# All 32 expert blocks beside the far group's fetches, none beside the near group's softmax sums

## What was changed

The split of blocks per pair goes from (2,6) to (0,8). The number of a far block's first slot is 0 instead of 8, and the waits for the weights and for the blocks' stores move to where they still stand ahead of their users.

```
-NCK=NODES//512; MIX=4; NH=NODES//128//2; TMP0=8192; EPI=(2,6); NEAR=4
+NCK=NODES//512; MIX=4; NH=NODES//128//2; TMP0=8192; EPI=(0,8); NEAR=4
...
 def edges_act(act,n,PSB,d,g,VA,VB,fill_done):
-    R=d[f"R{g}"].rearrange("(p c) k -> p c k",p=P); V=(VA,VB)[g]; k=EPI[g]; base=0 if g==0 else NEAR*EPI[0]
+    R=d[f"R{g}"].rearrange("(p c) k -> p c k",p=P); V=(VA,VB)[g]; k=EPI[g]; base=NEAR*EPI[0]*g
...
-        with act.If(V<=i):
-            for q in range(k): experts_act(act,n,PSB,d,base,i,k,q)
+        if k:
+            with act.If(V<=i):
+                for q in range(k): experts_act(act,n,PSB,d,base,i,k,q)
...
     pool.wait_ge(n.fo_st,16)
     ends(0,0,24)
-    pool.wait_ge(n.y_st,16*NCK+1)
     first_end(1)
     ends(0,24,48)
     first_patch(1)
     ends(0,48,NT)
-    pool.wait_ge(n.fo_st,32)
+    pool.wait_ge(n.fo_st,32); pool.wait_ge(n.y_st,16*NCK+1)
     ends(1,0,NT)
...
 def experts_pe(pe,n,PSB,g):
-    if g==0: pe.wait_ge(n.moe_w,112)
-    k=EPI[g]; base=0 if g==0 else NEAR*EPI[0]
+    pe.wait_ge(n.moe_w,112)
+    k=EPI[g]; base=NEAR*EPI[0]*g
...
             for g in range(2):
-                experts_pe(pe,n,PSB,g)
+                if EPI[g]: experts_pe(pe,n,PSB,g)
                 carry_pe(pe,n,PSB,ident,g)
```

## What the kernel has to compute

```
e     = leaky_relu(a_src[src] + a_dst[dst], 0.2)
e_max = segment_max(e, dst);  ee = exp(e - e_max[dst])
alpha = ee / (segment_sum(ee, dst)[dst] + 1e-16)
agg   = segment_sum(h[src] * alpha, dst)          # gives each node's scores, then its top 2 of 4 experts
for ei in range(4):                               # expert work does not depend on the scores
    hh  = gelu(x @ W1[ei] + b1[ei])               # 128 -> 256
    out = out + g[ei] * (hh @ W2[ei] + b2[ei])    # 256 -> 128, weighted by the gate g
```

## Baseline

| what | value |
|---|---|
| time, median of 3 runs | 5181.65 us (5180.68 to 5215.16) |
| profiled execution: own time / span | 5164.73 / 5163.2 us |
| busy PE / DVE / ACT / POOL | 55% / 65% / 29% / 38% of the span |
| mean granted clock | 0.78 |
| chain that ended last, by engine | PE 40%, DVE 29%, DVEq 11%, issue 6%, ACT 5%, DMA 5%, POOL 4% |

### Its profile

The page is one execution under the profiler, slowest core; times in us unless marked ns, Lnnn a source line. Parts: engine busy times, 40 slices in busy tenths (PEclk is TensorE's granted clock), DMA queues, the critical chain, the costliest instruction groups (busy, mean ns, idle before and its releaser), DMA issues.

```text
span 5163.2 us, 85472 instructions
## 1 busy us (share of the span) xinstructions
PE 2859.8 (55%) x31261; PEld 1762.4 (34%) x31264; DVE 3352.1 (65%) x6725; ACT 1502.6 (29%) x3922; POOL 1967.2 (38%) x1949
## 2 busy tenths in 40 slices
PE   0001111288867598876988779977635465661033
PEld 0001111167523476324874247732312222220033
DVE  9999999978677687586775867758433211111088
ACT  0000000066520376302764127641023333330000
POOL 0000000035245154032777776400072577775740
PEclk9997555699876699876998769987567788885566
DMA  4990000111110300002111130000242222222055
GB/s 164 382 381 32 0 0 0 51 30 35 24 31 18 73 19 16 1 1 54 11 22 19 19 45 17 4 1 1 43 98 89 61 67 71 74 69 62 10 182 173
DMA packets 315820, 316.26 MB, mean 61 GB/s; under 512 B 134156, under 2 KB 234200, under 8 KB 306232
## 3 DMA queue, kind: packets, MB, share of 16 engines
q1 hardware_dynamic: 174008, 197.50, 11.7%
q10 hardware_dynamic: 78336, 81.27, 5.4%
q0 software_dynamic: 63104, 32.48, 4.4%
HBM read 110.48 MB, written 208.96 MB: 62 GB/s over the span
## 4 chain that ended last, share of the span: by engine, by line
PE 40%; DVE 29%; DVEq 11%; issue 6%; ACT 5%; DMA 5%; POOL 4%; ACTq 1%; SPq 0%; POOLq 0%
PE PSB L1290 6%; DVE SA_ L1468 5%; PE PSB L1294 4%; PE PSB L384 3%; DVE SA_ L1458 3%; DMA VPAD<-s_TNT 3%; PE PSB L698 2%; PE PSB L368 2%; PE PSB L354 2%; ACT PRX L305 2%; DVE SA_ L602 2%; PE PSB L538 2%; DVEq L1559 2%; PE PSB L680 2%; POOL SA_ L1053 2%
## 5 line engine op out<-in xcount | busy, mean ns | idle before, releaser
L912 POOL DMA_INDIRECT SA_<-s_SK,BLKI x256 | 292.6, 1143 | 1424.7 <-DVE BLKI L1616 1025.9
L1022 POOL DMA_INDIRECT SA_<-s_T,GIX x512 | 509.3, 995 | 162.0 <-issue 154.8
L1043 POOL DMA_INDIRECT SA_<-s_T,GIX x512 | 503.4, 983 | 156.1 <-issue 156.1
L1582 PE MATMUL PSB<-ident,SA_ 128*128 128x128 f32 x448 | 82.0, 365 | 858.3 <-DVE SA_ L1549 596.1
L1290 PE MATMUL PSB<-VPAD,EH 128*128 128x512 f32 x512 | 295.3, 741 | 392.1 <-DMA VPAD<-s_TNT 392.1
L305 ACT ACTIVATE PRX<-PSB,MX 128x144 f32<-128x144 f32 x1024 | 376.2, 380 | 273.0 <-DVE MX L224 272.3
L1011 POOL DMA_INDIRECT s_AEXP<-fill,SIX x256 | 266.4, 1041 | 337.2 <-DVE SA_ L599 240.1
L973 DVE TENSOR_TENSOR SB_<-SA_,SB_ 128x1024 f32<-128x1024 f32 x16 | 19.6, 1226 | 551.4 <-ACT SB_ L990 551.4
L1582 PEld LDWEIGHTS PSB<-ident,SA_ 128*128 128x128 f32 x448 | 76.4, 196 | 863.6 <-DVE SA_ L1549 599.9
L1290 PEld LDWEIGHTS PSB<-VPAD,EH 128*128 128x128 f32 x512 | 120.5, 243 | 565.5 <-DMA VPAD<-s_TNT 417.1
L1490 ACT ACTIVATE SA_<-PSB 128x256 f32<-128x256 f32 x112 | 43.0, 384 | 895.3 <-PE PSB L1582 893.1
(11 more groups left out here) (423 smaller groups left out, 7424.1 us busy)
## 6 DMA issues: line engine op xcount, KB each, us to landing
s_R<-zero SPq DMA_DIRECT2D x384, 256.0 KB, 3.1
s_Y<-VPAD ACTq DMA_DIRECT2D x32, 1024.0 KB
s_AEXP<-zero SPq DMA_DIRECT2D x64, 256.0 KB, 3.1
SA_<-s_T,GIX POOLq DMA_INDIRECT x1024
SB_<-s_Y SPq DMA_DIRECT2D x16, 1024.0 KB, 5.4
SA_<-s_Y SPq DMA_DIRECT2D x16, 1024.0 KB, 5.0
s_R<-XPAD ACTq DMA_DIRECT2D x16, 768.0 KB, 4.2
SA_<-in_x SPq DMA_DIRECT2D x16, 512.0 KB, 9.6
```

The lines of the kernel that those rows point to most:

```text
L912: pool.indirect_dma_start(out=m.SI[:,o*BLK:(o+1)*BLK],out_offset=None,in_=d["SK"],in_offset=IOA(ap=m.BLKI[:,c,t:t+1],axis=0)).then_inc(n.l ...
L1022: pool.indirect_dma_start(out=n.GA[:,s,c,:],out_offset=None,in_=d["T0"],in_offset=IOA(ap=n.GIX[s][:,c:c+1],axis=0)).then_inc(n.gath[s],16)
L1043: pool.indirect_dma_start(out=n.GF[:,s,c,:],out_offset=None,in_=d["T1"],in_offset=IOA(ap=n.GIX[s][:,c:c+1],axis=0)).then_inc(n.gath[s],16)
```

## A guess before measuring

It took ScalarE's program order, expert blocks then one chunk's exponential, to bound the last third. Far blocks add 183 us, near chunks save 115, so 68 us more: 5250 us, range 5222 to 5282; slower by over 1% at 0.80.

## Measured

Slower: a run takes 1.2% more time than it did.

The changed kernel takes 5244.49 us (median of 4, 5225.03 to 5251.45) against 5181.16 us (median of 4, 5158.43 to 5215.16): 63 us more, a ratio of 1.0124 with a 95% interval of 1.009 to 1.0158, which is 47 to 82 us. The profiled execution took 5248.18 us, its span is 5246.6 us.

The account below looks back on a forecast made before the run.

Parts of the forecast that it names:

- Near stage: Last third, eight near chunks: without blocks, periods fall from 31.1 to an estimated 14.3 us, saving 118 us, counted as 115.
- The discount of 3 us for the far group's first fetch: Near chunks: this fetch, still running there, may hold back a few of the 118 us saved, so 115 were counted.
- Far stage: Far chunks, 618 us with 24 blocks, bound by ScalarE's order of blocks and tails: eight more blocks cost 183 us.
- the 22.9: Far chunks: us that each of the eight added blocks was taken to cost, 183 us in all.
- the forecast's sum of 68 us: Whole kernel: 183 us added in the far chunks minus 115 saved in the near ones, giving 5250 us.
- The rival: Far chunks: gap-free fetches bind, added blocks fit idle time, about 5067 us; given little, faster by over 1% at 0.04.
- The carry between the stages: Between near and far chunks: about 30 us, expected to stay.
- the moved wait for the experts' stores: Wait for the stored expert outputs, moved by the change: expected to free nothing.
- load, matmuls and evictions in sequence: One expert block: load, two matmul groups and ScalarE's evictions, 23.1 us in sequence, not hidden under other work.

## Review

### Why the prediction was right, and where its terms were off

**The main cause.** A block beside a near chunk cost less than a block beside a far chunk. Taking the eight blocks out of the near stage gave back 122.4 us, putting them into the far stage cost 187.2 us, and the difference, 64.8 us, is what the 63 us of the medians show. Seven of the near blocks had cost 17.5 us each and the first one nothing, while the eight cost 23.4 us each in the far stage. Each part was measured by itself: with no blocks beside the near chunks and still six beside each far pair, the near stage fell from 217.8 to 95.5 us; with the near blocks left in and eight beside each far pair, the far stage rose from 618.0 to 797.0 us.

**Near stage (forecast 115 to 118 us saved, measured 122.4).** The forecast said that VectorE would be left as the bound, with 14.3 us a chunk, of which an estimated 1.5 us were the wait for the exponential. It came to 95.4 / 7 = 13.6 us a chunk, as that wait is 0.7 us: VectorE's wait for the eight exponentials went from 128.5 to 5.6 us. The discount of 3 us for the far group's first fetch, which runs at the same time, had no row behind it and was not needed. The saving is seven periods of 31.1 - 13.6 = 17.5 us, less than a far block's 23 us, as part of a near block ran beside VectorE's own work: the 6.1 us that VectorE needs ahead of an exponential (3850.27 to 3856.41 in the changed kernel) stand in the chain now, and had run beside the block before. The eighth block cost nothing: it ran before the first chunk's data were there. In the kernel before, ScalarE issued that block's store at 3770.4 us and then waited 25.4 us for VectorE.

**Far stage (forecast 183 us more, measured 187.2).** The forecast multiplied eight blocks by 22.9 us, as blocks and chunk tails were one serial chain in ScalarE's program order. They cost 23.4 us each. The chain is right; the size is in part luck. No row shows the 22.9: the one block that the forecast read lasted 23.1 us and is among the longest of the kernel before, where two loads inside a chunk start 20.2 to 23.1 us apart, 22.0 in the mean. And two misses cancel in part in the forecast's sum of 68 us: the near stage saved 7.4 us more than the 115 that it counted, the far stage cost 4.2 us more. Nothing of the added blocks was hidden. VectorE's waits in the far stage, for the exponentials (L973) and for the fetched rows (L964), before:

```profile
L973 DVE TENSOR_TENSOR SB_<-SA_,SB_ 128x1024 f32<-128x1024 f32 x8 | 9.8, 1226 | 422.9 <-ACT SB_ L990 422.9
L964 DVE TENSOR_TENSOR XPAD<-SA_ 128x256 f32<-128x256 f32 x8 | 3.4, 429 | 93.8 <-DMA SA_<-s_T,GIX 93.8
```

and after:

```profile
L973 DVE TENSOR_TENSOR SB_<-SA_,SB_ 128x1024 f32<-128x1024 f32 x8 | 9.8, 1225 | 704.6 <-ACT SB_ L990 704.6
L964 DVE TENSOR_TENSOR XPAD<-SA_ 128x256 f32<-128x256 f32 x8 | 3.4, 430 | 0.0
```

They rose by 187.9 us in all, as much as the stage. The 93.8 us for the fetched rows are gone and bought nothing: in the far stage of the kernel before, the chain of waits named the blocks and no fetch. The rival was that the fetches, 82 us a chunk, were the true bound, and the blocks would fit in beside them. With half the fetches left out of the changed kernel the far stage stayed at 805.9 us against 805.2, so the fetches have no part in its path.

**What moves along.** The carry between the stages (31.1 us) and the 229.5 us from the far group's last scans to the fetches of segment ends that the nodes wait for are the same to a tenth of a microsecond before and after. So the moved wait for the experts' stores was worth nothing, as forecast: that wait had not been the last to end.

**What the forecast had not seen: what a block's 23 us are made of.** It named load, matmuls and evictions in sequence, which is the order, but the load costs more than its own time. With each block's load issued a block earlier, all else as changed, the block took 13.7 us, the kernel 5037.12 us, and the far stage ran into the fetches after all (about 580 us, with the chain on GpSimd). In the changed kernel, for the block from 4172.11 to 4195.48 us, one of the longer ones, the 9.6 us between 23.4 and 13.7 are: the load, 4172.11 to 4177.10, 5.0 us; the first group of 16 matmuls, 10.0 instead of 6.9 us, 3.1 us; and about 1.5 us at the end, in which TensorE had nothing to do while ScalarE evicted the last result and started the store and the next load. The 3.1 us are the clock. The windows of the changed kernel (length, TensorE busy, granted clock, DMA share, GB/s):

```profile
4171.00:4177.00 6.00, 0.00 (x0) 0.64 0.66 228
4177.00:4181.00 4.00, 3.90 (x5) 0.50 0.12 8
4181.00:4184.00 3.00, 3.00 (x6) 0.68 0.13 10
4184.00:4194.00 10.00, 9.97 (x24) 1.00 0.10 8
```

TensorE stood still for 6.8 us, and its first matmuls ran at a granted 0.50, the lower level (1.2 GHz), before it came back to 1.00 (2.4 GHz): 4 us at 0.50 and 3 us at 0.68 lose 2.0 + 1.0 = 3.0 us. The Trainium skill, "TensorE: Matmul & The Clock Gate", section "HAM oscillation — how this bites in real kernels", tells of the same thing: where the engine waits for a DMA between groups of matmuls, each group begins cold again. The trace agrees, group after group: in all 32 blocks of the changed kernel the first 16 matmuls took 8.65 to 10.07 us, and the second 16, right behind them, 6.88 us. With the load ahead, the windows of that run (length, busy us and count of TensorE, of its weight loads, of VectorE, ScalarE and GpSimd, clock, DMA share, GB/s) show blocks that follow each other at full clock, and the lower level only after the 20 us in which a chunk's tail and the pair's turn stop TensorE:

```profile
4205.00:4232.00 27.00, 26.81 (x63) 11.59 (x61) 0.00 (x0) 15.42 (x25) 20.41 (x22) 1.00 0.32 96
4232.00:4252.00 20.00, 0.00 (x0) 0.00 (x0) 8.73 (x34) 3.23 (x4) 15.42 (x16) 0.56 0.39 117
4252.00:4257.00 5.00, 4.14 (x5) 1.85 (x6) 0.00 (x0) 1.52 (x3) 3.78 (x5) 0.50 0.29 83
```

**Not settled.** The far stage's eight added blocks cost 187.2 us in the changed kernel and 179.0 us where the near blocks were left in. The 8.2 us lie in the first groups of matmuls of the blocks (303.4 against 298.0 us, so in the time at the lower clock) and in TensorE's waits for the loads (276.5 against 273.7 us). With six blocks beside each far pair the emptied near stage went the other way (612.5 us against 618.0), so what sets these few microseconds, no run shows.

### What to carry to other kernels

Price a piece of work that is moved by the time that it adds to the chain at each place, not by its busy time: the same eight blocks were worth 122 us where they were and 187 us where they went, as another engine's work ran beside part of them in one place only. Before work is moved to fill the idle time beside a fetch, look whether the chain names the fetch there; here it did not, and leaving out half of the fetches changed nothing. Where the chain names a small load in front of every block, try first to issue it one block ahead: that took 207 us off the changed kernel. On the kernel before it was not tried, so what it is worth without the move is not shown.

### What the runs showed of the hardware that was not expected

In the far stage of the changed kernel a 256 KB load of one block took 2.69 to 2.75 us at the start of the stage and of each pair (its piece in the chain of waits), but 3.9 to 5.1 us everywhere else. The slower ones stand right behind a store, issued 0.6 to 0.9 us ahead of them by the same engine: between two blocks the block's 1 MB store, behind a chunk's tail the 768 KB store of the chunk's sums. Ahead of the pair's first load at 4150.85 us the last store was issued 8.3 us earlier, at 4142.52. The window from 4171 to 4177 us holds 228 GB/s x 6 us = 1.37 MB, about store and load together. That the store is what makes the load late is argued from these rows, not tried. The Trainium skill, "DMA: Bandwidth & Descriptors", section "Anatomy of one DMA — SWDGE (gpsimd) path", gives a fit of 2.0 us plus the bytes at 436 KB per us; as an estimate that is 2.6 us for the load alone and 5.0 us for 1.31 MB. The fit is for GpSimd's DMAs and these are ScalarE's; the measured 2.75 us and the 4.95 us of the load in that window are near it.

In the block from 4172 to 4195 us a load ahead would pay twice, as the run with the loads moved shows: 5.0 us for the load and 3.1 us for the clock that TensorE loses while it waits. The load itself became no shorter there (4.6 us in the median from issue to landing); it only left the path.
